# The 64 channel value block computed in two column halves of TensorE's array

### What does this kernel compute?

```python
# layer 0: x + attention(_gn(x));  _gn: group norm with 32 groups
qkv = jnp.einsum('bchw,oc->bohw', x, w_qkv)              # 192 -> 3 x 192 channels, "pointwise"
qkv = lax.conv_general_dilated(qkv, w_dw, (1, 1), 'SAME', feature_group_count=3 * c)   # 3x3 per channel
q, k, v = jnp.split(qkv, 3, axis=1)                      # 4 heads of 48 channels
attn = softmax(l2norm(q) @ l2norm(k).T * temperature)    # 48 x 48 per head, over all 128 x 128 pixels
out = w_proj @ (attn @ v)
# layer 1: x + conv(_gn(x)) + bias; 128 taps in one row, 16 weights per channel, each held for 8 taps
```

### What was edited?

The block of 64 value channels is no longer one matmul of 64 weight columns over 512 pixels per product, but two over 256 pixels each: the first two rows of the quad in columns 0 to 63 of the array (partitions 0 to 63 of the bank), the other two in columns 64 to 127. The bank then holds 128 partitions of 256 elements; `y_high` and `y_low` take that shape, and the store of the unit becomes two, each counting 16 on the same semaphore, so the waits on it count by 32. Before every unit TensorE now does the semaphore increment (`settled`) which it did before only for the 64 channel block. TensorE's three iterations of the value loop are written out, and `quad_rows` takes a plain number as well as a loop register.

```diff
--- before.py
+++ after.py
@@ -44,6 +44,8 @@
 NQ = QK // P
 NV = NB - NQ
 UNITS = LOADS * NB
+HALF = LOAD_ROWS // 2
+BOTH = [16 if c1 - c0 == P else 32 for c0, c1 in BLOCKS]
 IN_SLOT = LOADS // 2
 AHEAD = 2
 
@@ -241,7 +243,8 @@
 
         def quad_rows(i, n):
 
-            return (xa_hi, xa_lo, xb)[i][:, bass.ds(n * LOAD_ROWS, LOAD_ROWS), :]
+            at = slice(n * LOAD_ROWS, (n + 1) * LOAD_ROWS) if isinstance(n, int) else bass.ds(n * LOAD_ROWS, LOAD_ROWS)
+            return (xa_hi, xa_lo, xb)[i][:, at, :]
 
         Q_SET = (acc[3], misc[0], misc[1])
         V_SET = (gram[0], gram[1], misc[1])
@@ -411,7 +414,13 @@
                     else:
                         dst = yv_dram[bass.ds(b, 1), bass.ds(first_row, LOAD_ROWS), c0 - QK:c1 - QK, :, :]\
                             .rearrange("b r p s w -> p (b r) (s w)")
-                    sp.dma_start(dst, ystage[0:c1 - c0, buf, :, :, :].rearrange("p r s w -> p r (s w)")).then_inc(stored, 16)
+                    if c1 - c0 == P:
+                        sp.dma_start(dst, ystage[:, buf, :, :, :].rearrange("p r s w -> p r (s w)")).then_inc(stored, 16)
+                    else:
+                        for half in range(2):
+                            sp.dma_start(dst[:, half * HALF:(half + 1) * HALF, :],
+                                         ystage[half * CB:(half + 1) * CB, buf, 0:HALF, :, :].rearrange("p r s w -> p r (s w)"))\
+                                .then_inc(stored, 16)
 
             def rows_stored(b, quads):
                 for t in range(NQ):
@@ -421,7 +430,7 @@
             def values_stored(b, even, odd):
                 for t in range(NV):
                     for stored, quads in zip(yv_stored[t], (even, odd)):
-                        sp.wait_ge(stored, 16 + (b * (LOADS // 2) + quads) * 16)
+                        sp.wait_ge(stored, 16 + (b * (LOADS // 2) + quads) * BOTH[NQ + t])
                         settled(sp)
 
             def load_tile(b, it, s, quads):
@@ -669,10 +678,10 @@
 
             def y_high(b, slot):
                 for n, t, bank, buf, stored, done in slot:
-                    m = BLOCKS[t][1] - BLOCKS[t][0]
-                    act.wait_ge(stored, 16 + (b * (LOADS if t < NQ else LOADS // 2) + done) * 16)
+                    nr = LOAD_ROWS if BOTH[t] == 16 else HALF
+                    act.wait_ge(stored, 16 + (b * (LOADS if t < NQ else LOADS // 2) + done) * BOTH[t])
                     act.wait_ge(y_full, unit(b, n, t) + 1)
-                    nc.scalar.activation(ystage[0:m, buf, :, 0, 1:1 + W], rows(bank[0:m, :]), ACT.Copy).then_inc(y_hi, 1)
+                    nc.scalar.activation(ystage[:, buf, 0:nr, 0, 1:1 + W], rows(bank[:, 0:nr * W]), ACT.Copy).then_inc(y_hi, 1)
 
             def step(b, slot, b2, at):
 
@@ -771,7 +780,7 @@
                     act.wait_ge(borders, 4 * (b + 1) + 2)
                     settled(act)
                     for t in range(NV):
-                        act.wait_ge(yv_stored[t][1], 16 + (b + 1) * (LOADS // 2) * 16)
+                        act.wait_ge(yv_stored[t][1], 16 + (b + 1) * (LOADS // 2) * BOTH[NQ + t])
                         settled(act)
                 for s in range(2):
                     values(b, it, s)
@@ -825,11 +834,16 @@
                         pe.wait_ge(normed, 2 + b * LOADS + n + 1)
                     win = [quad_rows(j, n) for j in range(3)]
                     pe.wait_ge(y_split, unit(b, n, t) + 1)
-                    if c1 - c0 < P:
-                        settled(pe)
+                    settled(pe)
                     for k, (blk, low, wblk) in enumerate(PRODUCTS):
-                        last = nc.tensor.matmul(bank[0:c1 - c0, :], w1[:, low, wblk, c0:c1], win[blk],
-                                                start=k == 0, stop=k == len(PRODUCTS) - 1, skip_group_check=True)
+                        if c1 - c0 == P:
+                            last = nc.tensor.matmul(bank[:, :], w1[:, low, wblk, c0:c1], win[blk],
+                                                    start=k == 0, stop=k == len(PRODUCTS) - 1, skip_group_check=True)
+                        else:
+                            for half in range(2):
+                                last = nc.tensor.matmul(bank[half * CB:(half + 1) * CB, 0:HALF * W], w1[:, low, wblk, c0:c1],
+                                                        win[blk][:, half * HALF:(half + 1) * HALF, :],
+                                                        start=k == 0, stop=k == len(PRODUCTS) - 1, skip_group_check=True)
                     last.then_inc(y_full, 1)
 
             def taps(bank, tile, g_in, g_band):
@@ -1043,7 +1057,9 @@
                 settled(pe)
                 v_main(b, (0, 0), True)
                 v_main(b, (0, 1))
-                halves(pe, lambda u: v_main(b, u), 1)
+                for j in range(1, MAIN // 2):
+                    v_main(b, (j, 0))
+                    v_main(b, (j, 1))
                 if ahead:
                     v_stats(b, (4, 0))
                 else:
@@ -1159,10 +1175,10 @@
 
             def y_low(b, slot):
                 for n, t, bank, buf, _, _ in slot:
-                    m = BLOCKS[t][1] - BLOCKS[t][0]
+                    nr = LOAD_ROWS if BOTH[t] == 16 else HALF
                     dve.wait_ge(y_hi, unit(b, n, t) + 1)
-                    nc.vector.tensor_tensor(ystage[0:m, buf, :, 1, 1:1 + W], rows(bank[0:m, :]),
-                                            ystage[0:m, buf, :, 0, 1:1 + W], ALU.subtract).then_inc(y_split, 1)
+                    nc.vector.tensor_tensor(ystage[:, buf, 0:nr, 1, 1:1 + W], rows(bank[:, 0:nr * W]),
+                                            ystage[:, buf, 0:nr, 0, 1:1 + W], ALU.subtract).then_inc(y_split, 1)
 
             def step(b, slot, b2, at):
```

### What does the profiler show before the change?

The page is one execution under the profiler, slowest core; times in us unless marked ns, Lnnn a source line. Parts: engine busy times, 40 slices in busy tenths (PEclk is TensorE's granted clock), DMA queues, the critical chain, the costliest instruction groups (busy, mean ns, idle before and its releaser), DMA issues. The chain is left out here.

```text
span 6367.2 us, 224452 instructions
## 1 busy us (share of the span) xinstructions
PE 5732.3 (90%) x87058; PEld 4823.7 (76%) x87058; DVE 3866.4 (61%) x7960; ACT 2988.3 (47%) x6260; POOL 1672.5 (26%) x1698
## 2 busy tenths in 40 slices
PE   0899999998999899998999899989999999978877
PEld 0677878787887778777878787878878787867777
DVE  6555665566556755566556655665556654556655
ACT  0443444344444444344434444444434443457777
POOL 7001620064005600362016300550036102631111
PEclk8999999999999999999999999999999999988999
DMA  5786778777886789668867797668866884569998
GB/s 150 194 212 170 211 190 212 181 210 179 217 214 174 191 205 219 174 184 196 218 176 203 183 218 200 189 181 212 218 170 185 206 219 140 159 208 299 300 301 273
DMA packets 1067259, 1295.54 MB, mean 203 GB/s; under 512 B 109616, under 2 KB 875776, under 8 KB 1036032
## 3 DMA queue, kind: packets, MB, share of 16 engines
q1 hardware_dynamic: 1041152, 1187.92, 70.9%
q0 software_dynamic: 25600, 100.67, 5.4%
HBM read 774.16 MB, written 514.22 MB: 202 GB/s over the span
## 5 line engine op out<-in xcount | busy, mean ns | idle before, releaser
L841 PE MATMUL bank<-bands,space 128*128 128x96 f16 x57024 | 2626.1, 208 | 153.2 <-DMA space<-y_scratch 56.7
L841 PEld LDWEIGHTS bank<-bands,space 128*128 128x128 f16 x57024 | 2538.5, 99 | 251.8 <-issue 122.6
L1164 DVE TENSOR_TENSOR space<-bank,space 128x512 f16<-128x512 f32 (+1 forms) x1280 | 881.3, 689 | 652.5 <-ACT space L675 651.6
L675 ACT ACTIVATE space<-bank 128x512 f16<-128x512 f32 (+1 forms) x1280 | 768.0, 600 | 872.9 <-PE bank L831 509.3
L1178 DVE TENSOR_TENSOR rows_sp<-bank,rows_sp 128x384 f16<-128x384 f32 x1056 | 572.1, 556 | 724.7 <-ACT rows_sp L691 717.6
L691 ACT ACTIVATE rows_sp<-bank 128x384 f16<-128x384 f32 x1056 | 511.1, 491 | 1046.4 <-PE bank L841 1042.2
L585 POOL MEMSET space<- 128x16 f16 (+2 forms) x32 | 3.5, 168 | 3179.7 <-DVE m L1247 3148.5
L831 PE MATMUL bank<-xa_hi,w 128*128 (+3 forms) x2560 | 775.1, 385 | 65.2 <-issue 34.4
L831 PE MATMUL bank<-xb,w 128*128 (+3 forms) x2560 | 767.5, 382 | 0.5 <-issue 0.5
L618 POOL TENSOR_TENSOR sq<-space 128x384 f32<-128x384 f32 x512 | 423.5, 827 | 818.1 <-ACT space L709 770.9
L1525 ACT ACTIVATE mixed_out<-bank,shift,t_sd 128x128 f32<-128x128 f32 x1536 | 555.2, 476 | 171.4 <-PE bank L1507 114.7
(11 more groups left out here) (149 smaller groups left out, 8233.5 us busy)
## 6 DMA issues: line engine op xcount, KB each, us to landing
space<-y_scratch SPq DMA_DIRECT2D x176, 1560.0 KB, 7.6
y_scratch<-space SPq DMA_DIRECT2D x768, 260.0 KB, 8.6
space<-yv_scratch SPq DMA_DIRECT2D x176, 780.0 KB, 4.4
stage<-in_x SPq DMA_DIRECT2D x480, 256.0 KB, 4.6
zin<-z_scratch SPq DMA_DIRECT2D x64, 1536.0 KB, 7.9
out<-mixed_out POOLq DMA_DIRECT2D x64, 1536.0 KB, 9.0
z_scratch<-space SPq DMA_DIRECT2D x168, 576.0 KB, 5.2
stage<-in_x SPq DMA_DIRECT2D x736, 128.0 KB, 5.0
```

Source lines behind the costliest of these rows:

```text
L675: nc.scalar.activation(ystage[0:m, buf, :, 0, 1:1 + W], rows(bank[0:m, :]), ACT.Copy).then_inc(y_hi, 1)
L841: last = nc.tensor.matmul(bank[:, i * BAND:(i + 1) * BAND], tile[:, g_in + i, y_low, dx:dx + W], bands[:, w_low, g_band + i, dx, :], start ...
L1164: nc.vector.tensor_tensor(ystage[0:m, buf, :, 1, 1:1 + W], rows(bank[0:m, :]), ystage[0:m, buf, :, 0, 1:1 + W], ALU.subtract).then_inc(y_s ...
```

### What were the times without the change?

| | |
|---|---|
| time, median of 3 | 6359.53 us |
| profiled execution, its own time | 6368.87 us |
| its span | 6367.2 us |
| TensorE matmul (PE) busy | 5732.3 us (90%), 87058 instructions |
| TensorE weight load (PEld) busy | 4823.7 us (76%) |
| VectorE (DVE) busy | 3866.4 us (61%) |
| ScalarE (ACT) busy | 2988.3 us (47%) |
| GpSimd (POOL) busy | 1672.5 us (26%) |
| DMA | 1295.54 MB, mean 203 GB/s |
| mean granted TensorE clock | 0.96 of full |

### What was expected?

The prediction took TensorE to bound the value phase, where the change acts. About 125 us saved less 25 given back made 6260 us, range 6210 to 6345; faster by over 0.2% had 0.85.

### What happened to the run time?

New time over old: 0.987, so faster.

The changed kernel takes 6274.98 us (median of 4 runs), 6361.35 before (4 runs): a ratio of 0.987, 95% interval 0.9847 to 0.9893, so 86 us faster.

The account below looks back on a forecast made before the run.

Parts of the forecast that it names:

- The price of a pair: Narrow value unit on TensorE: halves side by side, five pairs take 0.54 to 0.65 us, saving 110 to 138 us.
- The cost of changing width: Narrow value unit on TensorE: about 0.1 us for changing width, which stays after the change.
- The strongest way to the other side: Narrow unit: halves run one after the other, 1.08 us plus 256 x 0.1 of loads, about 6390 us; slower 0.10.
- What is given back: Value phase: 25 us of the saving lost, to TensorE's wait for VectorE's copy and the semaphore increments.
- VectorE's copy of the transposes: Every other value tile: TensorE may wait 0.1 to 0.2 us for it, some 170 tiles, about 20 us.
- the semaphore increments: Before all 1024 wide units on TensorE: priced at nothing to 10 us.
- TensorE's written-out loop: Value loop on TensorE: worth a few us at most; its waits for issue on the taps' line sum to 38.6.

### Why the change made the kernel 1.3% faster, and the prediction of 6260 us came near it

**The main cause.** The 64 channel block of the values is made 256 times, each a narrow unit on TensorE, 26 of them in the value phase of each of the 8 images. The kernel fell from 6361.35 to 6274.98 us because the ten half matmuls of a narrow unit run two at a time, each pair side by side in the two column halves of the array. From a unit's start to the next work on TensorE it took 1.20 us before and 0.70 (median of 256 units) after; TensorE's busy time fell by 128.7 us. With the same ten matmuls, but both of a pair in the same 64 columns, a unit took 1.21 us and the kernel was not faster than before (ratio 1.001, interval 0.9993 to 1.0027). TensorE had been busy for 93 to 99 us of every 100 in the value phase, so what it saved there could shorten the kernel. The unit's eviction became shorter too (0.42 us of VectorE instead of 0.68), and no run separates what that is worth.

**The price of a pair: right.** The prediction put a pair at 0.108 to 0.13 us, 0.54 to 0.65 a unit, and 110 to 138 us for 256 of them. The timeline shows 0.11 to 0.12, and 128 us. This fits the Trainium skill, "TensorEngine Tiling (Array Packing)", section "Key Properties", where different tiles of the array load weights and multiply in parallel, and the same page's section "Theoretical Speedup", up to 2x for a dimension of at most 64; here the products alone went from 1.08 to 0.57 us, 1.9x.

**The cost of changing width: right.** The prediction kept about 0.1 us a unit for going to 64 columns and back. A unit lasts 0.12 us longer than its five products of 0.216 before, and 0.67 to 0.74 against 0.54 after. The Trainium skill, "TensorEngine Tiling (Array Packing)", section "Key Properties", says that a change of tiling mode drains the engine. The traces agree in that the two changes of a unit cost some 0.12 us; they don't show what the engine does in that time.

**The strongest way to the other side: it didn't happen.** It was that the loads of one half hold back the other, and about 6390 us. The kernel with both matmuls in the same columns is that case in little: it took 6315.15 us, where the kernel before took 6303.62 on the same chip and the kernel before with the loop written out and the increments 6282.88.

**What is given back: too small and in the wrong place.** This is the term that missed. The prediction gave back 25 us: 20 because TensorE would wait for VectorE's copy of the transposes, and up to 10 for the semaphore increments. Its 20 us counted some 170 tiles in which a narrow unit covers that copy; the trace of before has 72 narrow units between two transposes. TensorE's wait for that copy didn't move (48.3 us before, 46.4 after). It waited instead for VectorE's low part of the value tile, which it needs before the first transposes of a tile: 20.1 us before and 64.1 after. As a result the value phases of images 1 to 7 saved 6.1 us each of the 13 that 26 units are worth; 48 us are missing in them. The last image, for which VectorE makes no statistics of a next image, saved 11.8 of 13. VectorE takes its work in order, and the statistics of the next image (its means and variances, for the norm) stand ahead of the low part. The narrow unit had been 1.2 us in which VectorE could catch up. With these statistics cut from 512 to 16 elements in both kernels, the change was worth 123.5 us (6289.84 to 6166.35) where it was worth 84 to 86 with full ones, though not on the same chip; images 1 to 7 saved 12.1 us each in the value phase (277.1 to 265.0), and the wait for the low part went from 11.1 to only 23.1 us. TensorE's idle time in these seven value phases rose by 4.5 us there (71.4 to 75.9), and by 39.1 with full statistics (79.4 to 118.5). So what is missing in the value phases is due to VectorE's statistics work.

**It isn't one slot of the tile.** With the narrow unit that stands ahead of the first transposes made as before, the kernel took 6268.76 us, and with the one between the transposes 6275.21, against 6276.76 for the changed kernel. Either way 72 units were 0.5 us longer, 36 us in all, and the end didn't move by what the runs resolve (some 17 us). With the statistics moved behind the low part it took 6266.54, which isn't resolved either; the value phases of images 1 to 7 fell by 1.8 us each, so the order alone may give back about a quarter of what is missing, and part of the wait moved to the copy (47.1 to 60.4 us).

**The loop and the increments.** The prediction had a gain of a few us at most for TensorE's written-out loop and a cost of nothing to 10 us for the increments. The two alone made the kernel 0.09 to 0.41% faster, 6 to 26 us. In the changed kernel's query/key phase wide units with an increment ahead of each start 1.08 us apart, as without it:

```profile
1102.51 0.59 PE L840 MATMUL bank<-xa_hi,w 128*128 x2
...
1103.58 0.59 PE L840 MATMUL bank<-xa_hi,w 128*128 x2
...
1104.66 0.59 PE L840 MATMUL bank<-xa_hi,w 128*128 x2
```

so they cost nothing that the trace shows, which leaves the 6 to 26 us to the loop. That is argued and not run by itself. If it holds, the loop was underpriced.

**The sum.** 125 saved and 25 given back were forecast, 100 us in all, and 86 were measured. Between the two traces TensorE is busy for 128.7 us less and idle for 33.6 us more, which makes the 95.1 us by which the span fell. So the saving was right and what is given back was too small. Its one large term, the wait for the copy, stayed at nothing (48.3 to 46.4 us), and a wait that the prediction didn't name grew by 44.0; shorter waits elsewhere made up for some of it, as those for issue on the taps (38.6 to 26.3 us). That 20 us stood in the sum for a wait that didn't come was luck: without them it would have missed by more.

**What stays open.** Why the written-out loop is faster isn't shown: TensorE's waits for issue on the taps are 38.6 us before, 8.2 with the loop and the increments alone, and 16.1 to 33.6 in the other kernels that have it written out. What the shorter eviction of the narrow unit is worth isn't shown. And the traced span fell by 95 us where the medians differ by 86; some 22 us of the 95 lie ahead of the first value phase and in layer 1, where the change saves 3 us by six narrow units and nothing more, so they are scatter for the most part.

### What carries over to other kernels?

A block of at most 64 output channels can be given to both column halves of the array, with the pixels split between them: here the unit's products took 0.57 us instead of 1.08, and VectorE's eviction of it 0.42 instead of 0.68. Before counting such a saving in full, look which engine used the time of the shortened work to catch up: here it was VectorE, only 66 to 70% busy, but in order and with 1.3 us of other work ahead of what TensorE waits for. A stage that lacks the suspected work (here the value phase of the last image) points to it in the trace, before any run; it lacks other work of the next image too, its loads among it, so it took the kernels with short statistics to show it.

### What did the runs show of the hardware?

- Two matmuls of 128x256 on 64 columns each, in different column halves and into the same PSUM bank, cost 0.11 to 0.12 us a pair, against 0.22 in the same half. The doubled weight loads did not show beyond that.
- An eviction's time goes by its elements per partition: 64x512 takes VectorE as long as 128x512, and 128x256 takes 0.42 us. From the groups of the kernel before and of the changed one:

```profile
L1164 DVE TENSOR_TENSOR space<-bank,space 128x512 f16<-128x512 f32 x1024 | 707.4, 691 | 585.5 <-ACT space L675 584.6
L1164 DVE TENSOR_TENSOR space<-bank,space 64x512 f16<-64x512 f32 x256 | 174.0, 680 | 67.0 <-ACT space L675 67.0
```

```profile
L1180 DVE TENSOR_TENSOR space<-bank,space 128x256 f16<-128x256 f32 x256 | 107.2, 419 | 0.4 <-ACT space L684 0.4
```
